# A DLRM tower on one core: how the ids of nine one-hot features reach all partitions, and the order of work up to the first pair of features

## The chip, the cores and the metric

The kernel runs on one NeuronCore of a Trainium2 chip. Its metric is the device time of one launch in microseconds (us), lower is better; the time quoted is the median of several executions. Five engines work side by side and meet only at semaphores: TensorE (PE in the rows: matmuls, and transposes by a matmul with the identity), VectorE (DVE), ScalarE (ACT), GpSimd (POOL) and SyncE (SP), which here only issues transfers. SBUF is the on-chip memory, PSUM the memory that TensorE writes into.

## The reference, cut to what matters

A batch of 512 rows has 26 ids and one dense vector of 128 numbers each. Every id picks a row of its own table; all pairs of the 27 vectors are multiplied, and three dense layers follow.

```python
e = jnp.stack([tbl_0[ids[:, 0]], ..., tbl_25[ids[:, 25]]], axis=1)      # 512 x 26 x 128
combined = jnp.concatenate([dense[:, None, :], e], axis=1)               # 512 x 27 x 128
interactions = jnp.einsum('bfd,bgd->bfg', combined, combined)
flat = interactions[:, iu, ju]                                           # 351 pairs
h = jnp.concatenate([dense, flat, dense], axis=1)
h = jnp.maximum(h @ W_top1 + b_top1, 0.0)
h = jnp.maximum(h @ W_top2 + b_top2, 0.0)
y = h @ W_top3
```

## The kernel before, in words

The batch is cut into four tiles of 128 rows. The embedding rows come in three ways.

*Gathers.* 17 features are fetched by indirect transfers that GpSimd issues: four for feature 20 (`single_rows`, L344) and 64 for the sixteen features of `SIXTEEN` (`rows`, L351). Each of the 64 is one chunk of 128 rows; four chunks make a group, which TensorE transposes into `xps` (L694). Tile t needs groups 4t to 4t+3, so the last tile needs the last gather. `rows` is a ring of 32 chunks: gather c waits for the PE group that held chunk c-32.

*One-hot matmuls.* Nine features have tables of only 1000 rows (`ONEHOT_FEATURES`, counted here 0 to 8). SP loads each table into `table`, a ring of 4. ScalarE rounds it to `table_hi` (L379) and again into the PSUM tensor `mps` (L382); VectorE subtracts the two into `table_lo` (L535, announced by `lo_ready`). VectorE compares the ids with the row numbers (L550), eight comparisons of a unit, into the ring `onehot`, and TensorE multiplies `table_hi` and `table_lo` by the result (L665, L666). Feature 0 is unit 0 and goes alone, its table in two halves (L371, L374, L531; matmuls at L641 and L646). Features 1 and 2 are unit 1, 3 and 4 unit 2, 5 and 6 unit 3, 7 and 8 unit 4. Part of unit 4 is put off to `rest` stages.

*The dense vector* is loaded and copied.

The comparisons need the ids of a feature on all 125 partitions. The kernel loads them as nine rows (`oh_ids_i`), casts them to f16 (L523), and TensorE spreads them with a matmul against `pick`, a matrix of ones and zeros that VectorE makes from the identity (L517). ScalarE then copies the spread ids from PSUM to `ids_sb` as int16 (L362). The nine features go in six pieces (`IDS_PIECES`); pieces 0 to 4 (features 0 to 6) are spread ahead of unit 0, piece 5 (features 7 and 8) behind it. Piece 4 takes the same two banks, `xps[:, 2:4]`, as piece 1, and unit 1 takes them next; `IDS_BEFORE` makes TensorE wait ahead of a unit until ScalarE has copied a piece out.

After the one-hot units, every engine follows the list `STAGES`: parts of the pair products (L731), remaining groups, transposes of the pairs (L748), and the layers (L770, L774, L796, L806), tile by tile. Order is written out by hand; each engine works strictly in the order of its code.

Of the kernel before, what the change touches and what calls it, by code (L numbers as in the profile page):

```python
# [5 lines left out]
BATCH, DIM = 512, 128  # L6
P = 128
# [18 lines left out]
N_ALONE = 1  # L26
# [30 lines left out]
IDS_PIECES = [(0, 1), (1, 3), (3, 4), (4, 5), (5, 7), (7, 9)]  # L57
# [6 lines left out]
IDS_BEFORE = {("unit", 1): 5, ("unit", 2): 6}  # L64
IDS_FIRST, IDS_COPIES = (2, 3), {0: (4, 5)}
DENSE_BEHIND, DENSE_UNIT = 4, 1
# [60 lines left out]
def build(nc, dense, gather_ids, onehot_ids, tables, single_table, sixteen_tables, w_dense, w_pairs, b1, w2, b2, w3, out):  # L127
# [6 lines left out]
    with ExitStack() as ctx:  # L134
# [15 lines left out]
        oh_ids_i = sb("oh_ids_i", [N_ONEHOT, BATCH], i32)  # L150
        oh_ids = sb("oh_ids", [N_ONEHOT, BATCH], f16)
        pick = sb("pick", [N_ONEHOT, N_ONEHOT, P], f16)
# [36 lines left out]
        ids_home = [(gps[:, 0:1], 0), (xps[:, 2:4], 0), (gps[:, 1:2], 0), (xps[:, 1:2], 0), (xps[:, 2:4], 2), (gps[:, 0:2], 3)]  # L189
# [9 lines left out]
        ids_spread, ids_ready = sem("ids_spread"), sem("ids_ready")  # L199
# [100 lines left out]
        def _(sp):  # L300
            sp.dma_start(gidx[:], gather_ids).then_inc(gidx_loaded, 16)
            for n in range(N_ONEHOT):
# [9 lines left out]
                else:  # L312
                    sp.dma_start(table[0:ROW_PARTS_MAIN, r], rows_of[0:ROW_PARTS_MAIN]).then_inc(table_loaded[r], 16)
                    sp.dma_start(table[ROW_PARTS_MAIN:, r], rows_of[ROW_PARTS_MAIN:]).then_inc(table_loaded[r], 16)
                if n == DENSE_BEHIND:
                    sp.dma_start(dense_t[:], dense).then_inc(dense_loaded, 16)
# [39 lines left out]
        def _(act):  # L356
# [9 lines left out]
            def split_high(n):  # L366

                if n < N_ALONE:
# [5 lines left out]
                    nc.scalar.copy(high[:, 0:HALF_ROWS * DIM].bitcast(f32r), table[:, n, first]).then_inc(half_high, 1)  # L374
                act.wait_ge(table_loaded[n % TABLE_RING], 32 * (n // TABLE_RING + 1))
# [32 lines left out]
            copy_ids(1)  # L408
            split_high(0)
            for piece in IDS_FIRST:  # L410
                copy_ids(piece)
# [85 lines left out]
        def _(dve):  # L497
# [19 lines left out]
            nc.vector.tensor_copy(pick[:], ident[0:N_ONEHOT, 0:N_ONEHOT].unsqueeze(2).to_broadcast(  # L517
                [N_ONEHOT, N_ONEHOT, P])).then_inc(pick_ready, 1)
# [6 lines left out]

            def split_low(n):

                if n < N_ALONE:
                    first = slice(0, HALF_ROWS)
                    dve.wait_ge(half_high, n + 1)  # L530
                    nc.vector.tensor_tensor(table_lo[:, n, first], table[:, n, first], high[:, 0:HALF_ROWS * DIM].rearrange(  # L531
                        "p (k d) -> p k d", d=DIM), ALU.subtract).then_inc(half_lo, 1)
# [6 lines left out]
            for u, unit in enumerate(UNITS):  # L539
                dve.wait_ge(ids_ready, 1 + next(i for i, (_, end) in enumerate(IDS_PIECES) if unit[-1] < end))  # L540
                if 0 < u < N_ALONE:
                    split_low(u)
# [331 lines left out]
```

## Time and profile before

| what | value |
|---|---|
| median of 3 runs | 106.66 us (106.34 to 107.16) |
| the profiled execution, its own time | 105.67 us |
| span of the profiled execution, first to last instruction | 103.9 us |
| TensorE busy | 92.1 us (89%) |
| VectorE busy | 52.3 us (50%) |
| ScalarE busy | 47.9 us (46%) |
| GpSimd busy | 69.0 us (66%), 78 instructions |
| bytes moved by DMA | 11.38 MB, mean 109 GB/s |
| mean granted TensorE clock | 0.967 |

The span is 1.8 us shorter than the execution's own time: that is what lies around the instructions. A granted clock of 1.00 is the full 2.4 GHz, 0.50 is 1.2 GHz. Times in the rows below count from the start of the span.

### The profile page before, as it was taken

To read this page: it belongs to the slowest core of one execution; us is meant where nothing else is said; L and a number is where in the kernel's file an instruction comes from. 1 tells how busy PE (TensorE), PEld (TensorE's weight loads), DVE (VectorE), ACT (ScalarE), POOL (GpSimd) and SP (SyncE) were. 2 spreads that over 40 slices of the span, in tenths; PEclk is the share of its full clock that TensorE was granted. 3 is DMA by queue.
4 is the path that set the end of the run, shared out by engine and by line. 5 is a ranking of instruction groups with operands and counts; after the bars stand their busy time and mean duration, and the time that the engine had idled before them with its cause. 6 is when DMAs were issued, how large, how long until landed. Compare 5 with 4: busy or idle time off the path is not lost.

```text
span 103.9 us, 3361 instructions
## 1 busy us (share of the span) xinstructions
PE 92.1 (89%) x1489; PEld 76.1 (73%) x1489; DVE 52.3 (50%) x98; ACT 47.9 (46%) x78; POOL 69.0 (66%) x78
## 2 busy tenths in 40 slices
PE   0499949999999999999997599999999998968992
PEld 0117817788888888999885498998898997824970
DVE  5568969989879998930043203611107220107311
ACT  4289699675984974520146010541235122224030
POOL 5777777778778777777777777777777777700000
PEclk9999995899999999999999957999999999999999
DMA  1799999989999962122222122222222212210000
GB/s 34 205 247 249 216 226 225 232 211 241 230 250 234 215 205 76 46 50 60 58 54 57 50 57 55 52 50 55 52 63 60 63 54 57 51 32 0 0 6 1
DMA packets 4799, 11.38 MB, mean 109 GB/s; under 512 B 1935, under 2 KB 1935, under 8 KB 4784
## 3 DMA queue, kind: packets, MB, share of 16 engines
q1 hardware_dynamic: 2590, 6.68, 26.0%
q0 software_dynamic: 2176, 4.46, 17.8%
q8 instruction: 12, 0.20, 0.9%
q10 hardware_dynamic: 18, 0.02, 0.1%
q14 instruction: 3, 0.02, 0.1%
HBM read 11.15 MB, written 0.00 MB: 107 GB/s over the span
## 4 chain that ended last, share of the span: by engine, by line
PE 66%; DMA 12%; POOL 6%; issue 5%; ACT 4%; DVE 3%; SPq 2%; DVEq 0%
PE xps L665 10%; PE xps L666 9%; DMA table<-tbl 8%; POOL rows L351 6%; PE gps L731 6%; PE mps L774 6%; PE xps L694 6%; PE mps L796 6%; PE gps L665 5%; PE gps L666 5%; PE xps L731 4%; PE gps L786 3%; DMA rows<-sixteen_tables,row_of 2%; PE mps L770 2%; DMA gidx<-gather_ids 2%
## 5 line engine op out<-in xcount | busy, mean ns | idle before, releaser
L351 POOL DMA_INDIRECT rows<-sixteen_tables,row_of x64 | 63.3, 989 | 19.5 <-issue 18.3
L550 DVE TENSOR_SCALAR onehot<-ids_sb,row_id 125x1024 fp32r<-125x1024 int16 (+1 forms) x40 | 25.4, 696 | 1.5 <-ACT ids_sb L362 1.5
L665 PE MATMUL xps<-onehot,table_hi 125*128 125x512 f32 (+1 forms) x48 | 18.2, 389 | 1.4 <-ACT ids_sb L362 1.4
L666 PE MATMUL xps<-onehot,table_lo 125*128 125x512 f32 (+1 forms) x48 | 17.4, 372 | 0.0
L391 ACT COPY xt<-xps 128x512 f32<-128x512 f32 (+2 forms) x17 | 9.3, 570 | 15.2 <-PE xps L694 15.2
L598 DVE TENSOR_SCALAR h<-mps,b_sb 128x128 f32<-128x128 f32 x10 | 3.5, 349 | 20.5 <-PE mps L774 12.9
L665 PEld LDWEIGHTS xps<-onehot,table_hi 125*128 125x128 f32 x48 | 9.7, 202 | 3.5 <-ACT ids_sb L362 1.9
L535 DVE TENSOR_TENSOR table_lo<-table,mps 125x1024 fp32r<-125x1024 f32 (+1 forms) x9 | 10.4, 1159 | 2.9 <-ACT mps L382 2.9
L774 PE MATMUL mps<-pairs_t,wp 117*128 117x128 f32 x72 | 10.9, 290 | 0.4 <-DVE pairs_t L587 0.4
L666 PEld LDWEIGHTS xps<-onehot,table_lo 125*128 125x128 f32 x48 | 9.6, 201 | 1.4
L694 PE MATMUL xps<-ident,rows 128*128 128x128 f32 x64 | 9.5, 277 | 1.0 <-DMA rows<-sixteen_tables,row_of 1.0
L665 PE MATMUL gps<-onehot,table_hi 125*128 125x512 f32 (+1 forms) x32 | 10.3, 342 | 0.0
L774 PEld LDWEIGHTS mps<-pairs_t,wp 117*128 117x128 f32 x72 | 9.6, 203 | 0.7 <-DVE pairs_t L587 0.6
L666 PE MATMUL gps<-onehot,table_lo 125*128 125x512 f32 (+1 forms) x32 | 10.1, 336 | 0.0
L382 ACT CAST mps<-table 125x1024 fp32r<-125x1024 f32 (+1 forms) x9 | 8.8, 977 | 2.4 <-DVE table_lo L535 2.4
L379 ACT CAST table_hi<-table 125x1024 fp32r<-125x1024 f32 (+1 forms) x9 | 9.3, 1030 | 0.8 <-DMA table<-tbl 0.8
L452 ACT ACTIVATE h<-mps,b_sb 128x128 f32<-128x128 f32 x10 | 3.7, 367 | 12.1 <-PE mps L774 10.2
L694 PEld LDWEIGHTS xps<-ident,rows 128*128 128x128 f32 x64 | 7.2, 141 | 2.5 <-issue 1.4
L731 PE MATMUL xps<-xt 128*27 128x27 f32 x512 | 6.8, 199 | 1.8 <-issue 1.1
L796 PE MATMUL mps<-h,w_sb 128*128 128x128 f32 x64 | 8.3, 279 | 0.1
L568 DVE STREAM_TRANSPOSE z<-gps 128x288 f32<-128x288 f32 x6 | 2.4, 455 | 11.4 <-PE gps L731 11.4
L731 PEld LDWEIGHTS xps<-xt 128*27 128x27 f32 x512 | 5.7, 111 | 3.3 <-issue 1.5
(71 smaller groups left out, 112.9 us busy)
## 6 DMA issues: line engine op xcount, KB each, us to landing
table<-tbl SPq DMA_DIRECT2D x8, 480.0 KB
rows<-sixteen_tables,row_of POOLq DMA_INDIRECT x64, 4.9
wp<-w_pairs SPq DMA_DIRECT2D x1, 702.0 KB
wd<-w_dense SPq DMA_DIRECT2D x1, 512.0 KB, 9.5
w_sb<-w SPq DMA_DIRECT2D x1, 512.0 KB
table<-tbl SPq DMA_DIRECT2D x2, 240.0 KB
dense_t<-dense SPq DMA_DIRECT2D x1, 256.0 KB, 9.8
table<-tbl SPq DMA_DIRECT2D x8, 20.0 KB
```

Of the source, the lines that this page charges most:

```text
L351: nc.gpsimd.indirect_dma_start(rows[:, c % ROWS_RING, :], None, sixteen_tables, bass.IndirectOffsetOnAxis(ap=row_of[:, c:c + 1], axis=0),) ...
L379: nc.scalar.copy(table_hi[:, n % SPLIT_RING, first:], table[:, n % TABLE_RING, first:]).then_inc(hi_ready, 1)
L382: nc.scalar.copy(high[:, first * DIM:].bitcast(f32r), table[:, n % TABLE_RING, first:]).then_inc(high_ready, 1)
L391: nc.scalar.copy(xt[:, t].rearrange("d (s q) m -> d q s m", q=Q)[:, q:q + nq, :, SIXTEEN_SLOT:SIXTEEN_SLOT + 16], home[:, 0, 0:item[2] * P ...
L535: nc.vector.tensor_tensor(table_lo[:, n % SPLIT_RING, first:], table[:, n % TABLE_RING, first:], high[:, first * DIM:].rearrange("p (k d) ...
L550: nc.vector.tensor_scalar(onehot[:, step % ONEHOT_RING, 0:width], ids_of(u), row_id[:, k:k + 1], None, ALU.is_equal).then_inc(onehot_dve, 1)
L665: nc.tensor.matmul(o, table_hi[:, r, k, :], ids, start=(k == 0 and (x == 0 or u < LAST_UNIT)), stop=False)
L666: last = nc.tensor.matmul(o, table_lo[:, r, k, :], ids, start=False, stop=(k == ROWS_PER_PART - 1 and (x > 0 or u < LAST_UNIT)))
L694: last = nc.tensor.transpose(home[:, 0, x * P:(x + 1) * P], rows[:, (item[1] + x) % ROWS_RING, :], ident[:])
L731: last = nc.tensor.matmul(products(t)[s * Q:s * Q + N_SLOTS, q // Q_PER_BANK, c:c + N_SLOTS], x, x, start=True, stop=True)
L774: last = nc.tensor.matmul(o, wp[:, c, cols], pairs_t[:, c, :], start=False, stop=(c == K_CHUNKS - 1))
L796: last = nc.tensor.matmul(o, w2_sb[:, k, n * P:(n + 1) * P], h1[:, k, 0:P], start=(k == 0), stop=(k == N1 - 1))
```

## The change

Four things change together.

1. The nine rows of ids are prepared on the host as int16 and loaded as such.
2. Features 7 and 8 are no longer spread by TensorE. A transfer of SP, issued behind table 5, reads their 1024 ids once for each of 128 partitions and writes them to `ids_sb` (2 KB for each partition, 256 KB). VectorE waits for it ahead of unit 4.
3. Features 5 and 6 (piece 4) are spread behind unit 0, into the two banks of `gps`, so piece 4 no longer uses the banks of unit 1. TensorE waits for piece 4 ahead of unit 2, for piece 3 ahead of the transposes of feature 20, and no longer for a piece ahead of unit 1. `pick` is made in two parts, 5 columns of 128 before the ids and 2 later.
4. ScalarE and VectorE get another order up to unit 1.

```diff
-IDS_PIECES = [(0, 1), (1, 3), (3, 4), (4, 5), (5, 7), (7, 9)]
+IDS_PIECES = [(0, 1), (1, 3), (3, 4), (4, 5), (5, 7)]
+IDS_BY_DMA = (7, 9)
+EARLY_PICKS, N_PICKS = 5, 7
-IDS_BEFORE = {("unit", 1): 5, ("unit", 2): 6}
-IDS_FIRST, IDS_COPIES = (2, 3), {0: (4, 5)}
-DENSE_BEHIND, DENSE_UNIT = 4, 1
+IDS_BEFORE = {("single",): 4, ("unit", 2): 5}
+IDS_COPIES = {0: (2, 3, 4)}
+DENSE_BEHIND, DENSE_UNIT, IDS_BEHIND = 4, 1, 5
...
-        ids_home = [(gps[:, 0:1], 0), (xps[:, 2:4], 0), (gps[:, 1:2], 0), (xps[:, 1:2], 0), (xps[:, 2:4], 2), (gps[:, 0:2], 3)]
+        ids_home = [(gps[:, 0:1], 0), (xps[:, 2:4], 0), (gps[:, 1:2], 0), (xps[:, 1:2], 0), (gps[:, 0:2], 3)]
...
+                if n == IDS_BEHIND:
+                    first, end = IDS_BY_DMA
+                    sp.dma_start(ids_sb[:, first:end, :], onehot_ids[first:end].rearrange("f b -> (f b)").unsqueeze(0).to_broadcast(
+                        [P, (end - first) * BATCH])).then_inc(ids_loaded, 16)
...
                     nc.scalar.copy(high[:, 0:HALF_ROWS * DIM].bitcast(f32r), table[:, n, first]).then_inc(half_high, 1)
+                    copy_ids(1)
...
             copy_ids(0)
-            copy_ids(1)
             split_high(0)
-            for piece in IDS_FIRST:
-                copy_ids(piece)
...
+            make_picks(0, EARLY_PICKS)
...
             for u, unit in enumerate(UNITS):
-                dve.wait_ge(ids_ready, 1 + next(i for i, (_, end) in enumerate(IDS_PIECES) if unit[-1] < end))
-                if 0 < u < N_ALONE:
-                    split_low(u)
+                if unit[-1] < IDS_BY_DMA[0]:
+                    dve.wait_ge(ids_ready, 1 + next(i for i, (_, end) in enumerate(IDS_PIECES) if unit[-1] < end))
+                else:
+                    dve.wait_ge(ids_loaded, 16)
                 width = len(unit) * BATCH
                 for k in range(ROWS_PER_PART):
                     if u == 0 and k == HALF_ROWS:
-                        split_low(0)
+                        half_split_low(0)
+                        make_picks(EARLY_PICKS, N_PICKS)
...
-                    if u >= N_ALONE and k < len(unit):
-                        split_low(unit[k])
+
+                    x = k - 1 if u == N_ALONE else k
+                    if u >= N_ALONE and 0 <= x < len(unit):
+                        split_low(unit[x])
+                if u == 0:
+                    split_low(0)
...
-            for piece in range(5):
+            for piece in range(4):
                 spread_ids(piece)
             pe.wait_ge(masks_made, 2)
             for i, item in enumerate(FIRST_ITEMS):
                 fill_xps(i)
                 if item == ("unit", 0):
-                    spread_ids(5)
+                    pe.wait_ge(pick_ready, 2)
+                    spread_ids(4)
```

ScalarE's order from its second copy of ids (features 1 and 2, 125x1024) to the copy of unit 0, before. `table_loaded2` is the landing of the table of feature 2:

```order
L362 CAST ids_sb<-xps 125x1024 [waits ids_spread]
L371 CAST table_hi<-table 125x512 [waits half_loaded0]
L374 CAST mps<-table 125x512
L379 CAST table_hi<-table 125x512 [waits table_loaded0]
L382 CAST mps<-table 125x512
L362 CAST ids_sb<-gps 125x512 [waits ids_spread]
L362 CAST ids_sb<-xps 125x512 [waits ids_spread]
L379 CAST table_hi<-table 125x1024 [waits table_loaded1]
L382 CAST mps<-table 125x1024 [waits lo_ready]
L379 CAST table_hi<-table 125x1024 [waits table_loaded2]
L382 CAST mps<-table 125x1024 [waits lo_ready]
L362 CAST ids_sb<-xps 125x1024 [waits ids_spread]
```

The same stretch of the changed kernel:

```order
L378 CAST table_hi<-table 125x512 [waits half_loaded0]
L381 CAST mps<-table 125x512
L369 CAST ids_sb<-xps 125x1024 [waits ids_spread]
L387 CAST table_hi<-table 125x512 [waits table_loaded0]
L390 CAST mps<-table 125x512
L387 CAST table_hi<-table 125x1024 [waits table_loaded1]
L390 CAST mps<-table 125x1024 [waits lo_ready]
L387 CAST table_hi<-table 125x1024 [waits table_loaded2]
L390 CAST mps<-table 125x1024 [waits lo_ready]
L369 CAST ids_sb<-gps 125x512 [waits ids_spread]
L369 CAST ids_sb<-xps 125x512 [waits ids_spread]
L369 CAST ids_sb<-gps 125x1024 [waits ids_spread]
```

The copy of 1024 ids moved behind the first half of table 0, and the two copies of 512 ids, which stood ahead of table 1, now stand behind table 2.

TensorE between the second half of unit 0 and the first matmul of unit 1, before:

```order
L646 MATMUL xps<-onehot,table_lo 128x512 x3
L702 MATMUL gps<-oh_ids,pick 128x512 [waits ids_ready]
L702 MATMUL gps<-oh_ids,pick 128x512
L665 MATMUL xps<-onehot,table_hi 128x512 [waits onehot_dve,lo_ready,ids_ready]
L666 MATMUL xps<-onehot,table_lo 128x512
```

and in the changed kernel:

```order
L661 MATMUL xps<-onehot,table_lo 128x512 x3
L717 MATMUL gps<-oh_ids,pick 128x512 [waits ids_ready,pick_ready]
L717 MATMUL gps<-oh_ids,pick 128x512
L680 MATMUL xps<-onehot,table_hi 128x512 [waits onehot_dve,lo_ready]
L681 MATMUL xps<-onehot,table_lo 128x512
```

Unit 1 has lost its wait for `ids_ready`. The two spreading matmuls ahead of it keep theirs: they wait until the third piece of ids has been copied out of `gps`.

## Rows read from the trace of the kernel before

**Rows 1.** Timeline of GpSimd: start us, us, instruction, idle before and releaser.
```profile
2.97 1.15 POOL L344 DMA_INDIRECT single_rows<-tbl,gidx  x1 [0.68 <-DMA gidx<-gather_ids]
...
8.40 0.94 POOL L351 DMA_INDIRECT rows<-sixteen_tables,row_of  x1 [0.30 <-issue]
...
32.51 1.41 POOL L351 DMA_INDIRECT rows<-sixteen_tables,row_of  x1 [0.30 <-issue]
...
89.99 0.94 POOL L351 DMA_INDIRECT rows<-sixteen_tables,row_of  x1 [0.30 <-issue]
```

**Rows 2.** Waits of GpSimd: waiter, releaser, us in total, times, longest.
```profile
POOL rows L351 <- issue: 18.3, 60, 0.3
POOL rows L351 <- PE xps L694: 1.2, 4, 0.3
```

**Rows 3.** Page, costliest groups: busy us, mean ns of one, idle before.
```profile
L351 POOL DMA_INDIRECT rows<-sixteen_tables,row_of x64 | 63.3, 989 | 19.5 <-issue 18.3
```

**Rows 4.** Chain that ended last, near its end: start us, us, what.
```profile
87.49 0.94 POOL rows L351
...
88.73 2.57 DMA rows<-sixteen_tables,row_of
...
91.44 0.52 PE xps L694 x3
...
92.76 0.31 PE xps L694
...
102.11 0.26 ACT table L473
```

**Rows 5.** Timeline of TensorE, the two groups that waited for gathers.
```profile
87.70 0.63 PE L694 MATMUL xps<-ident,rows 128*128 128x128 f32 x4 [0.50 <-DMA rows<-sixteen_tables,row_of]
...
91.44 0.52 PE L694 MATMUL xps<-ident,rows 128*128 128x128 f32 x3 [0.46 <-DMA rows<-sixteen_tables,row_of]
```

**Rows 6.** Timeline of ScalarE ahead of unit 1.
```profile
9.08 0.59 ACT L362 CAST ids_sb<-xps 125x512 int16<-125x512 f32 x1
...
12.37 1.05 ACT L379 CAST table_hi<-table 125x1024 fp32r<-125x1024 f32 x1 [0.79 <-DMA table<-tbl]
13.32 1.01 ACT L382 CAST mps<-table 125x1024 fp32r<-125x1024 f32 x1
14.27 1.00 ACT L362 CAST ids_sb<-xps 125x1024 int16<-125x1024 f32 x1
```

**Rows 7.** Timeline of VectorE.
```profile
2.17 1.33 DVE L517 CAST pick<-ident 9x1152 f16<-9x1152 f32 x1
...
14.36 1.22 DVE L535 TENSOR_TENSOR table_lo<-table,mps 125x1024 fp32r<-125x1024 f32 x1 [0.86 <-ACT mps L382]
...
32.35 4.73 DVE L550 TENSOR_SCALAR onehot<-ids_sb,row_id 125x1024 fp32r<-125x1024 int16 x7
```

**Rows 8.** Timeline of TensorE around the end of unit 0 and the start of unit 1.
```profile
12.63 1.07 PE L646 MATMUL xps<-onehot,table_lo 125*128 125x512 f32 x4
13.64 0.60 PE L702 MATMUL gps<-oh_ids,pick 9*128 9x512 f16 x2
...
15.69 0.76 PE L665 MATMUL xps<-onehot,table_hi 125*128 125x512 f32 x1 [1.45 <-ACT ids_sb L362]
```

**Rows 9.** Chain in unit 1: start us, us, what.
```profile
18.58 0.43 PE xps L665
...
19.34 0.23 PE xps L665
```

**Rows 10.** Busy time by stretches of 1 us and of 5 us: PE, PEld, DVE, ACT, POOL, then PEclk, DMA share, GB/s.
```profile
16.00:17.00 1.00, 1.00 (x3) 0.81 (x3) 1.00 (x3) 1.00 (x2) 0.70 (x2) 0.50 1.00 232
...
35.00:40.00 5.00, 5.00 (x24) 4.14 (x23) 4.63 (x7) 3.56 (x4) 3.78 (x5) 1.00 0.65 184
```

**Rows 11.** Timeline of SP: issues of the main parts of tables 5 and 6.
```profile
12.86 0.33 SPq L313 DMA_DIRECT2D table<-tbl  x1
...
15.61 0.33 SPq L313 DMA_DIRECT2D table<-tbl  x1
```

More of the change, by code:

```diff
@@ L149, in build @@
         rows = sb("rows", [P, ROWS_RING, DIM])
-        oh_ids_i = sb("oh_ids_i", [N_ONEHOT, BATCH], i32)
+        oh_ids_i = sb("oh_ids_i", [N_ONEHOT, BATCH], mybir.dt.int16)
         oh_ids = sb("oh_ids", [N_ONEHOT, BATCH], f16)
-        pick = sb("pick", [N_ONEHOT, N_ONEHOT, P], f16)
+        pick = sb("pick", [N_ONEHOT, N_PICKS, P], f16)
         ids_sb = sb("ids_sb", [P, N_ONEHOT, BATCH], mybir.dt.int16)
@@ L198, in build @@
         oh_ids_loaded, oh_ids_ready, pick_ready = sem("oh_ids_loaded"), sem("oh_ids_ready"), sem("pick_ready")
-        ids_spread, ids_ready = sem("ids_spread"), sem("ids_ready")
+        ids_spread, ids_ready, ids_loaded = sem("ids_spread"), sem("ids_ready"), sem("ids_loaded")
         table_loaded = [sem(f"table_loaded{i}") for i in range(TABLE_RING)]
@@ L516, in _, with make_picks @@
             dve.wait_ge(masks_made, 1)
-            nc.vector.tensor_copy(pick[:], ident[0:N_ONEHOT, 0:N_ONEHOT].unsqueeze(2).to_broadcast(
-                [N_ONEHOT, N_ONEHOT, P])).then_inc(pick_ready, 1)
+            def make_picks(first, end):
+                nc.vector.tensor_copy(pick[:, first:end], ident[0:N_ONEHOT, first:end].unsqueeze(2).to_broadcast(
+                    [N_ONEHOT, end - first, P])).then_inc(pick_ready, 1)
+            make_picks(0, EARLY_PICKS)
             dve.wait_ge(base_step, 5)
@@ L524, in _, with half_split_low @@
             dve.wait_ge(row_id_ready, 1)
-            def split_low(n):
[L528 to L532, printed above, removed]
+            def half_split_low(n):
+                first = slice(0, HALF_ROWS)
+                dve.wait_ge(half_high, n + 1)
+                nc.vector.tensor_tensor(table_lo[:, n, first], table[:, n, first], high[:, 0:HALF_ROWS * DIM].rearrange(
+                    "p (k d) -> p k d", d=DIM), ALU.subtract).then_inc(half_lo, 1)
+            def split_low(n):
                 dve.wait_ge(high_ready, n + 1)
@@ L856 @@
     gather_ids = dram("gather_ids", np.concatenate([single_ids, sixteen_ids], axis=1))
-    onehot_ids = dram("onehot_ids", ids[:, ONEHOT_FEATURES].T)
+    onehot_ids = dram("onehot_ids", np.ascontiguousarray(ids[:, ONEHOT_FEATURES].T).view(np.int16)[:, ::2])
     dense = dram("dense", np.asarray(inputs["r_dense_features"]).reshape(TILES, P, DIM).transpose(2, 0, 1))
```

## Prediction

> **What bounds the kernel now.** The page first makes TensorE the suspect: 92.1 us busy out of a span of 103.9 us. The chain that ended last says something else about its end. Read backwards, the last result waits for layers that need the last chunk (a transpose at 92.76), the three chunks before it at 91.44, and these wait for a gather's landing [rows 4]. Ahead of that the chain stands on GpSimd, issue after issue back to 80 us, one of which is shown [rows 4].
>
> So the second view is GpSimd's own timeline. It issues 68 gathers, the first at 2.97, the last at 89.99 [rows 1]. An undisturbed one takes 0.94 us, and the next follows after 0.30 us. The waits show no break: of 64 gathers of `rows`, 60 had only that 0.30 ahead of them, and the four put down to a matmul had 0.3 each, 1.2 in all, which is the same gap [rows 2]. The work that such a gather waits for is a group transposed 32 gathers ago, long done. **GpSimd therefore never waits for TensorE after 2.97.** The train is 67 steps from 2.97 to 89.99, 1.30 us each; at the undisturbed 0.94 + 0.30 it would take 83.1 us and end its last issue at 86.1. The other 3.9 us are stretched issues: 64 x (0.989 - 0.94) = 3.1 us in `rows` [rows 3], the rest mostly in the four for feature 20.
>
> The third view is TensorE where the two meet. It waited for gathers twice, 0.50 us at 87.70 and 0.46 us at 91.44 [rows 5]. So TensorE reaches the end 0.96 us ahead of the gathers, and from there 12 us of dependent work are left [rows 4], in which nothing of the head takes part. A TensorE that is earlier gains nothing at the end; one that is later by up to 0.96 us loses nothing.
>
> The fourth view is the head, where the change is. TensorE ends unit 0 and the spreading of features 7 and 8 near 14.2 and stands still until 15.69, when unit 1 starts; the releaser named is ScalarE's copy of ids [rows 8], which ends at 15.27 [rows 6]. But two waits end there almost together: table 2 lands and ScalarE starts on it at 12.37, after 0.79 us of idle time, its second rounding ends at 14.33 [rows 6], and VectorE's subtraction runs from 14.36 to 15.58 [rows 7]. Unit 1 needs that one too. Behind the pause the granted clock is 0.50 (1.2 GHz) [rows 10], matmuls go by at 0.43 us each instead of 0.23 until 19.34 [rows 9].
>
> **The change part by part.**
>
> *Unit 1 loses its wait for the ids.* The next thing late is `lo_ready` for table 2 at 15.58, with the landing of table 2 behind it. Nothing that the change touches stands ahead of table 2 in SP's queue, so I keep 12.37. TensorE gains at most 15.69 - 15.58 = 0.1 us there.
>
> *The spreading ahead of unit 1.* The two matmuls of piece 4 wait for the copy of the third piece. ScalarE did that copy ahead of the fourth, at 9.08 [rows 6]; now it stands behind the second rounding of table 2: 14.33 + 0.59 = 14.9. Two matmuls that took 0.60 us before [rows 8], or 0.86 at 0.43 each when the clock is low, end at 15.5 to 15.8. So unit 1 starts between 15.6 and 15.8: **-0.1 to +0.1 us**, against 15.69.
>
> *The clock.* TensorE spread seven features ahead of unit 0 and now spreads five; VectorE's `pick` shrinks from 1152 to 640 columns, 1.33 x 640/1152 = 0.74 us, so that start moves up by some 0.5 us; ScalarE has 1.0 us of id copies less ahead of the first half table [rows 6], and VectorE's comparisons of unit 0 no longer stand behind the second half subtraction (about half of 1.22 us) [rows 7]. Unit 0 may end some 2 us earlier, near 11 to 12, and with table 2 fixed, that becomes idle time in front of 14.9. The low clock behind a pause costs here some 8 matmuls from 15.69 to 19.34 [rows 8, 9], 8 x 0.20 = 1.6 us. It may be given back in part (the low stretch begins earlier and ends earlier) or be paid twice. From 0 to twice the price, TensorE moves by -1.6 to +1.6 us. I take 0, the nearest row being that the price is already paid.
>
> On this the Trainium skill has a rule, TensorE: Matmul & The Clock Gate, HAM oscillation: a wait long enough lets the array be throttled again, and the next work starts cold. The trace agrees, 0.50 behind the pause. By it alone, the longer pause would speak against this change.
>
> *Copies of ids.* ScalarE copied 2 x 1024 ids behind table 2, and now 2 x 512 + 1024: 2 x 0.59 + 1.00 = 2.2 us against 2.0. Piece 4 ends at 16.5; it is wanted only ahead of unit 2, behind the 32 matmuls of unit 1 (7.4 us and more at 0.23 each). Hidden.
>
> *The transfer of 256 KB.* It is issued behind table 5, at about 12.86 + 0.7 = 13.6 [rows 11], and wanted by VectorE ahead of unit 4, in the run of comparisons that began at 32.35 [rows 7]: at least 18 us of cover, and queued behind it on VectorE would be the tables 7 and 8. At 232 GB/s, the rate of the full stretch [rows 10], it takes 1.1 us of all DMA engines. Everything of SP behind it lands up to 1.1 us later; this queue runs dry in the stretch 35 to 40, whose DMA share is 0.65 [rows 10], and the weights behind the tables are wanted only behind VectorE's last comparisons, later than 32.35 + 4.73 = 37.1. Cost 0; uncovered it would be 1.1 us. SP's issue of table 6 waits until 15.61 [rows 11], so 0.35 us of issuing fits ahead of it.
>
> *GpSimd's train.* This is the only term that reaches the end. The first gather waits for its ids, not for anything changed. It took 1.15 us while VectorE made `pick` (2.17 to 3.50); with `pick` done by 2.91 it can be 0.94: **-0.2 us** [rows 1, 7]. The longest one took 1.41 and began 0.16 us after a run of comparisons [rows 1, 7]. Comparisons keep their number, but their starts shift and a second cast of `pick` (some 0.3 us) is added. One more such hit costs 0.47, one less gives 0.47. Range of the term: -0.7 to +0.6.
>
> The Trainium skill (SBUF — State Buffer, Who interferes with whom) says why a shorter cast can help GpSimd: some VectorE operations take a port pair that GpSimd needs to write descriptors, and hold it for the whole instruction. The rows fit it.
>
> **Sum**, against the profiled execution: 105.67 - 0.2 = 105.5 us. The median of the three runs stands 1.0 us higher than that execution (106.66); on that scale 106.66 - 0.2 = 106.5.
>
> **The rivals.**
>
> *TensorE's lead passes through to the end.* If GpSimd had slack, a head without the low clock and with unit 1 earlier would give up to 1.6 + 0.1 = 1.7 us: 105.0. For it speaks only TensorE's 89% busy and the share of the chain on it; against it, 68 issues without a break and two waits for gathers right before the end. It also needs table 2 or the clock to come out better than I take them. Chance 0.08.
>
> *GpSimd's train shortens by more than counted.* The stretch above undisturbed issues is 3.9 us. If the other spacing of VectorE's work takes away a third of it, 1.3 us go: 105.4. Against it: all comparisons behind 16 us, where most of them lie, stay as they are. Chance 0.05.
>
> *Slower: TensorE falls behind the gathers.* The pause ahead of unit 1 grows from 1.5 to 3 us or more and the low clock is paid twice, +1.6, and the spreading adds 0.1. Of 1.7 us, 0.96 are absorbed at 87.70 and 91.44, 0.8 reach the end: 107.4. This decides from 0.96 us of delay on; more than 1% needs 2.1 us. Chance 0.12, a third of it beyond 1%.
>
> *The change does not do what it says:* unit 1 starts no earlier, since table 2 holds it. That is the forecast itself, with the end held by GpSimd. Chance 0.75.
>
> **How the numbers follow.** Predicted is the likeliest, 106.5. The forecast with its train term spans 106.0 to 107.2; the slower case at 107.4 and the faster ones near 105.0 to 105.4 lie outside or at the edge. With 2 in 10 left out, the range is 105.7 to 107.3, in which the spread of the three runs before (0.8 us) has room too. About 1%, 1.07 us, is what a measurement of this kernel can tell from no change. Faster by over 1%: of the two faster rivals' 0.13 some 0.03 stays within 1%, and the forecast's low edge adds 0.02, so 0.12. Slower by over 1%: a third of 0.12, and 0.03 for the forecast's high edge, so 0.07. Within: the other 0.81.
>
> **What would show it.** Right: GpSimd's first gather near 2.97 and its last at 89.5 to 90.3, with 0.3 gaps throughout; the chain through gathers ahead of 91; table 2's first rounding at 12.37 with longer idle time ahead of it; unit 1 at 15.6 to 15.8 behind the spreading; unit 4's comparisons without a wait. Wrong: a last gather before 89, a wait of GpSimd's for a transpose longer than 0.3, a TensorE that reaches the last groups with no wait, a second stretch of clock 0.50 before 25, or a span that follows unit 1's start.

## The result, and the profile after

The changed kernel took 108.68 us (median of 7 executions, 107.71 to 111.3) against 106.66 us before. Three of the seven, the profiled one of 111.23 us among them, ran in a slow state with a lower granted clock (0.922 to 0.938 against 0.952 in the other four), so the ratios here and below compare fast executions only. The ratio is **1.0135, 95% interval 1.0089 to 1.0182**, and a second comparison gave 1.0259 (1.0208 to 1.0311). Both say slower, by 1.4% and by 2.6%; their intervals do not overlap, and why the two differ is not settled. The forecast was 106.5 us with a range of 105.7 to 107.3, and 0.07 for slower by over 1%.

| | before | after | after, second profile |
|---|---|---|---|
| span of the profiled execution | 103.9 us | 109.5 us | 108.1 us |
| TensorE busy | 92.1 us | 92.7 us | 91.6 us |
| GpSimd busy | 69.0 us | 71.9 us | 71.5 us |
| unit 1 starts on TensorE | 15.69 | 14.27 | 14.41 |
| unit 2 starts on TensorE | 25.02 | 22.02 | 23.73 |
| last gather issued | 89.99 | 92.87 | 92.34 |
| transposes of the last group's first three chunks | 91.44 | 96.32 | 94.99 |

The second profile of the changed kernel (r1_after below) is of an execution of 109.81 us. Sizes are taken from both.

GpSimd's timeline of the changed kernel (start, duration, idle before and releaser), the answer to [rows 1]:

```profile
2.93 1.11 POOL L351 DMA_INDIRECT single_rows<-tbl,gidx  x1 [0.64 <-DMA gidx<-gather_ids]
...
5.72 1.18 POOL L351 DMA_INDIRECT single_rows<-tbl,gidx  x1 [0.30 <-issue]
7.21 3.70 POOL L351 DMA_INDIRECT single_rows<-tbl,gidx  x1 [0.30 <-issue]
11.21 1.49 POOL L358 DMA_INDIRECT rows<-sixteen_tables,row_of  x1 [0.30 <-issue]
...
92.87 0.94 POOL L358 DMA_INDIRECT rows<-sixteen_tables,row_of  x1 [0.30 <-issue]
```

The gaps are 0.30 us as before: GpSimd still waits for nobody. But one gather, the fourth, takes 3.70 us instead of 0.94. Before, it was:

```profile
7.16 0.94 POOL L344 DMA_INDIRECT single_rows<-tbl,gidx  x1 [0.30 <-issue]
```

That alone moves the train by 2.8 us, and the last issue stands at 92.87 against 89.99. VectorE's timeline in the same stretch, the answer to [rows 7]:

```profile
7.00 0.28 DVE L524 CAST pick<-ident 9x256 f16<-9x256 f32 x1
7.20 1.66 DVE L561 TENSOR_SCALAR onehot<-ids_sb,row_id 125x512 fp32r<-125x512 int16 x4
8.78 0.67 DVE L544 TENSOR_TENSOR table_lo<-table,mps 125x512 fp32r<-125x512 f32 x1
9.38 1.40 DVE L561 TENSOR_SCALAR onehot<-ids_sb,row_id 125x1024 fp32r<-125x1024 int16 x2
10.71 1.20 DVE L544 TENSOR_TENSOR table_lo<-table,mps 125x1024 fp32r<-125x1024 f32 x1
```

The new small cast stands at 7.00, ahead of the comparisons. The stalled gather starts with them (7.21 against 7.20) and ends at 10.91, behind the last comparison of the run. The second profile shows the same loss spread over several gathers:

```profile
7.05 2.07 POOL L351 DMA_INDIRECT single_rows<-tbl,gidx  x1 [0.30 <-issue]
9.43 2.32 POOL L358 DMA_INDIRECT rows<-sixteen_tables,row_of  x1 [0.31 <-issue]
12.05 1.49 POOL L358 DMA_INDIRECT rows<-sixteen_tables,row_of  x1 [0.30 <-issue]
```

The head on TensorE and ScalarE, the answer to [rows 6, 8]. First ScalarE, then TensorE, of the changed kernel:

```profile
10.91 1.05 ACT L387 CAST table_hi<-table 125x1024 fp32r<-125x1024 f32 x1 [0.41 <-DMA table<-tbl]
11.94 1.02 ACT L390 CAST mps<-table 125x1024 fp32r<-125x1024 f32 x1
12.89 0.58 ACT L369 CAST ids_sb<-gps 125x512 int16<-125x512 f32 x1
```

```profile
13.62 0.59 PE L717 MATMUL gps<-oh_ids,pick 9*128 9x512 f16 x2 [2.16 <-ACT ids_sb L369]
14.27 0.50 PE L680 MATMUL xps<-onehot,table_hi 125*128 125x512 f32 x1
...
22.02 0.48 PE L680 MATMUL gps<-onehot,table_hi 125*128 125x512 f32 x1
```

Before, unit 2 started here:

```profile
25.02 0.48 PE L665 MATMUL gps<-onehot,table_hi 125*128 125x512 f32 x1
```

In this pair of profiles table 2 is taken up at 10.91 instead of 12.37, unit 1 starts 1.4 us earlier and unit 2 3.0 us earlier. But most of the other 1.6 us is the clock, which was full here and 0.50 behind the pause in the profile of before, and the second profiles turn it round. These are the stretches from 14 to 20 us of the kernel before (r5_before below) and of the changed kernel (r1_after):

```profile
14.00:20.00 6.00, 5.54 (x24) 4.12 (x24) 6.00 (x9) 5.64 (x6) 4.78 (x5) 1.00 0.99 236
```

```profile
14.00:20.00 6.00, 5.94 (x20) 4.48 (x19) 6.00 (x9) 5.40 (x7) 4.78 (x5) 0.72 0.98 233
```

There the kernel before starts unit 1 at 15.19 and unit 2 at 23.27, the changed one 14.41 and 23.73: earlier at unit 1, later at unit 2. In the first profile TensorE has its three us of lead, and gives all of it back in waits for gathers:

```profile
39.08 0.63 PE L709 MATMUL xps<-ident,rows 128*128 128x128 f32 x4 [0.91 <-DMA rows<-sixteen_tables,row_of]
...
55.73 0.66 PE L709 MATMUL xps<-ident,rows 128*128 128x128 f32 x4 [3.01 <-DMA rows<-sixteen_tables,row_of]
...
90.55 0.63 PE L709 MATMUL xps<-ident,rows 128*128 128x128 f32 x4 [0.29 <-DMA rows<-sixteen_tables,row_of]
...
96.32 0.52 PE L709 MATMUL xps<-ident,rows 128*128 128x128 f32 x3 [2.49 <-DMA rows<-sixteen_tables,row_of]
```

It waited 6.7 us for gathers in four places, where the kernel before waited 0.96 us in two [rows 5], and 3.2 us in two in its second profile. The chain now stands 42% on GpSimd and 32% on TensorE; before it stood 66% on TensorE and 6% on GpSimd. The chain near its end, the answer to [rows 4]:

```profile
91.62 4.56 DMA rows<-sixteen_tables,row_of
...
96.32 0.52 PE xps L709 x3
...
98.19 0.88 PE xps L747 x64
```

and the granted clock in the tail (stretch, length, busy times, then PEclk, DMA share, GB/s):

```profile
98.00:100.00 2.00, 1.81 (x66) 0.78 (x66) 0.85 (x2) 0.43 (x2) 0.00 (x0) 0.59 0.00 0
100.00:102.00 2.00, 1.97 (x8) 1.37 (x7) 1.37 (x5) 1.25 (x4) 0.00 (x0) 0.56 0.00 0
```

Before, in the same part of the work:

```profile
98.00:100.00 2.00, 1.91 (x16) 1.65 (x15) 0.61 (x2) 0.63 (x2) 0.00 (x0) 1.00 0.00 0
```

So the 5.6 us between the two profiled spans are: 91.62 - 88.73 = 2.9 us of later issue, 4.56 - 2.57 = 2.0 us of later landing, and (109.5 - 96.32) - (103.9 - 91.44) = 0.7 us of a tail that begins behind a wait and runs partly at 1.2 GHz, where the same tail before ran at full clock. In the second profile (108.1) it is 2.4 (issue at 91.09), 1.2 (landing 3.76) and 0.6. The later landing varies without the change too: r2_picks_early below landed its last gather 4.32 us after issue and was no slower than before in the timing.

### The profile page after: what moved, and what is told of

It is laid out like the page before. It is cut to its first block, busy times and chain, and to the rows that moved or that the text cites. A ratio compares the mean times of both kernels' runs of the same rounds, so it can differ in the third digit from the quotient of the medians.

```text
span 109.5 us, 3360 instructions
## 1 busy us (share of the span) xinstructions
PE 92.7 (85%) x1487; PEld 76.8 (70%) x1487; DVE 51.7 (47%) x99; ACT 47.6 (44%) x77; POOL 71.9 (66%) x78
## 4 chain that ended last, share of the span: by engine, by line
POOL 42%; PE 32%; issue 14%; DMA 8%; DVE 1%; ACT 0%
POOL rows L358 36%; PE mps L790 7%; DMA rows<-sixteen_tables,row_of 6%; POOL single_rows L351 6%; PE mps L812 5%; PE xps L747 4%; PE xps L709 4%; PE gps L802 3%; PE gps L747 3%; PE mps L786 3%; PE mps L822 2%; DMA gidx<-gather_ids 2%; PE mps L764 1%; PE xps L764 1%; DVE pairs_t L602 1%
## 5 line engine op out<-in xcount | busy, mean ns | idle before, releaser
L680 PE MATMUL xps<-onehot,table_hi 125*128 125x512 f32 (+1 forms) x48 | 17.2, 368 | 0.1
L681 PE MATMUL xps<-onehot,table_lo 125*128 125x512 f32 (+1 forms) x48 | 16.5, 354 | 0.0
L709 PE MATMUL xps<-ident,rows 128*128 128x128 f32 x64 | 10.0, 279 | 6.7 <-DMA rows<-sixteen_tables,row_of 6.7
L790 PE MATMUL mps<-pairs_t,wp 117*128 117x128 f32 x72 | 11.7, 305 | 0.2 <-DVE pairs_t L602 0.2
L790 PEld LDWEIGHTS mps<-pairs_t,wp 117*128 117x128 f32 x72 | 10.5, 219 | 0.6 <-DVE pairs_t L602 0.5
L680 PEld LDWEIGHTS xps<-onehot,table_hi 125*128 125x128 f32 x48 | 9.0, 188 | 1.9 <-DVE table_lo L544 0.6
L681 PEld LDWEIGHTS xps<-onehot,table_lo 125*128 125x128 f32 x48 | 9.1, 189 | 1.2
L747 PE MATMUL xps<-xt 128*27 128x27 f32 x512 | 7.4, 208 | 1.8 <-issue 1.3
L747 PEld LDWEIGHTS xps<-xt 128*27 128x27 f32 x512 | 6.2, 120 | 3.3 <-issue 2.2
```

The lines of the kernel that those rows point to most:

```text
L680: nc.tensor.matmul(o, table_hi[:, r, k, :], ids, start=(k == 0 and (x == 0 or u < LAST_UNIT)), stop=False)
L681: last = nc.tensor.matmul(o, table_lo[:, r, k, :], ids, start=False, stop=(k == ROWS_PER_PART - 1 and (x > 0 or u < LAST_UNIT)))
L709: last = nc.tensor.transpose(home[:, 0, x * P:(x + 1) * P], rows[:, (item[1] + x) % ROWS_RING, :], ident[:])
L747: last = nc.tensor.matmul(products(t)[s * Q:s * Q + N_SLOTS, q // Q_PER_BANK, c:c + N_SLOTS], x, x, start=True, stop=True)
L790: last = nc.tensor.matmul(o, wp[:, c, cols], pairs_t[:, c, :], start=False, stop=(c == K_CHUNKS - 1))
```

## The experiments

Ratios are to the kernel before, timed on the same chip, with their 95% intervals. The last column is what the profile says of GpSimd: the two longest of the gathers that start between 6.5 and 13 us, in order of time, and the start of the last one.

| kernel | ratio | two longest gathers; last issue |
|---|---|---|
| r1_after | 1.0259 (1.0208 to 1.0311) | 2.07, 2.32; 92.34 |
| r2_picks_early | 1.0004 (0.9956 to 1.0052) | 1.08, 1.18; 89.74 |
| r3_low_first | 1.0257 (1.0214 to 1.0301) | 3.85, 1.49; 93.70 |
| r4_before_xfer | 0.9998 (0.9967 to 1.0028) | 1.05, 1.45; 90.05 |
| r5_before | 0.9987 (0.9960 to 1.0014) | 1.05, 1.45; 90.06 |
| r6_pick_act | 1.0093 (1.0048 to 1.0137) | 1.08, 1.19; 90.12 |
| r7_before_cast | 1.0242 (1.0138 to 1.0347) | 3.00, 1.49; 92.14 |
| r8_f32_copy | 1.0270 (1.0154 to 1.0387) | 2.48, 2.32; 92.28 |
| r9_pick_ahead | 1.0168 (1.0081 to 1.0255) | 2.08, 2.31; 91.69 |
| r10_plain_copy | 1.0126 (1.0059 to 1.0193) | 1.14, 2.62; 91.08 |
| r11_before_64 | 0.9617 (0.9540 to 0.9694) | 1.24, 1.49; 87.30 |
| r12_early_64 | 0.9538 (0.9463 to 0.9614) | 1.08, 1.19; 86.40 |
| r13_memset | 1.0189 (1.0085 to 1.0293) | 2.95, 1.48; 92.02 |
| r14_fifth_compare | 0.9995 (0.9934 to 1.0056) | 1.05, 1.18; 89.72 |
| r15_cast_in_gap | 0.9976 (0.9935 to 1.0018) | 1.01, 1.45; 90.09 |
| r16_late_pick | 1.0040 (0.9987 to 1.0092) | 1.19, 1.28; 89.98 |

### Which part of the change costs

**r1_after**: no edit.

> The changed kernel once more, as the base of the others on this chip. Theory A (VectorE's closely packed work stretches one early gather, GpSimd's train ends later): span near 106 to 107 us, one gather before 12 us of 3 us or more instead of 0.94, the last gather issued 2 to 3 us later than 89.99. Theory B (the 256 KB transfer delays the gathers' landings): all gathers issue in time, only landings are late, and 107.7 us or more all the same.

One gather of 3 us or more was expected; it came as 2.07, 2.32 and 1.49. The train ended 2.4 us late. The stall is there again, and its form varies between executions.

**r2_picks_early**, one cast less in the packed stretch:

```diff
-EARLY_PICKS, N_PICKS = 5, 7
+EARLY_PICKS, N_PICKS = 7, 7
...
                         half_split_low(0)
-                        make_picks(EARLY_PICKS, N_PICKS)
```

> The changed kernel, with all seven pick columns made early and no second cast between VectorE's subtraction and the comparisons of unit 0. Theory A in its narrow form (the small cast catches the fourth gather at 7.2 us): the fourth gather is back to about 1 us, the last gather issues near 90, 1.3 to 3 us faster than the changed kernel. If it is the comparisons that catch it: the fourth gather stays above 2 us and the time is the same. Theory B: the same time as the changed kernel.

GpSimd's timeline of this kernel:

```profile
7.15 1.08 POOL L351 DMA_INDIRECT single_rows<-tbl,gidx  x1 [0.30 <-issue]
8.54 1.18 POOL L358 DMA_INDIRECT rows<-sixteen_tables,row_of  x1 [0.31 <-issue]
...
89.74 0.94 POOL L358 DMA_INDIRECT rows<-sixteen_tables,row_of  x1 [0.30 <-issue]
```

The comparisons stand where they stood (7.24 against 7.20), the second cast is gone, the stall is gone, and with it the whole loss: 1.0004. The rest of the change is worth nothing at the end. This kernel starts unit 1 at 14.79 but unit 2 at 24.16, behind the 23.27 of r5_before, so it has no lead left there.

**r3_low_first**: the second subtraction back ahead of comparisons 4 to 7, the cast still directly ahead of them.

```diff
                         half_split_low(0)
+                        split_low(0)
                         make_picks(EARLY_PICKS, N_PICKS)
...
-                if u == 0:
-                    split_low(0)
```

> The changed kernel, with the second subtraction of table 0 back ahead of comparisons 4 to 7 of unit 0. It moves these comparisons away from the start of the fourth gather by 0.7 us or more. Theory A, comparisons: the fourth gather is shorter, the train ends 1 to 3 us earlier, TensorE's unit 1 starts at most 0.5 us later, which is hidden; time 106 to 107 us. Theory B: no faster than the changed kernel.

The earlier end of the train that was expected did not come. The fourth gather was undisturbed (0.95), but the next took 3.85, with the cast at 8.30. The stall moved with the cast.

**r4_before_xfer**: the kernel before with a transfer of 256 KB added behind table 5.

```diff
+                if n == 5:
+                    sp.dma_start(spare[:, 0, :], onehot_ids[7:8].rearrange("f b -> (f b)").unsqueeze(0).to_broadcast([P, BATCH])).then_inc(spare_loaded, 16)
```

> The kernel before, with only the transfer added: 256 KB, the ids of one feature read once per partition, issued behind table 5 into a tile that nothing reads. Its result is used nowhere. Theory A: same time as before within 0.3 us, the last gather issued near 90. Theory B: slower by 1 to 2 us, gathers land later.

0.9998. The transfer costs nothing, as forecast, and theory B is out. In the changed kernel it landed 9.4 us after its issue at 12.65, some 12 us before VectorE wanted it.

**r5_before**: the kernel before once more.

> The kernel before once more, for a second profile. GpSimd's train should repeat (last gather issued at 89.99 within 0.2 us, the gather at 7.16 near 0.94). If the landing of the last gathers is what varies between executions, it takes more than 2.57 us here and the span is 104 to 105.5; if it does not vary, the span is 103.9 again.

The train repeated to 0.1 us (90.06). The span was 105.0, 1.1 us longer than in the first profile: the group of four at 88.11 waited for a gather that took 2.90 us to land, and the eight matmuls of L796 behind that wait took 1.71 us on the chain, where eight of the same in the first profile were busy for 1.06. This is most of the 1.0 us between the first profile and the median.

**r6_pick_act**: the second part of `pick` made by ScalarE.

```diff
             split_high(0)
+            act.wait_ge(masks_made, 1)
+            nc.scalar.copy(pick[:, EARLY_PICKS:N_PICKS], ident[0:N_ONEHOT, EARLY_PICKS:N_PICKS].unsqueeze(2).to_broadcast(
+                [N_ONEHOT, N_PICKS - EARLY_PICKS, P])).then_inc(pick_ready, 1)
...
                         half_split_low(0)
-                        make_picks(EARLY_PICKS, N_PICKS)
```

> The changed kernel, with the second part of pick made by ScalarE while it waits for table 1, so that VectorE goes from its subtraction straight to the comparisons. Theory A (the small cast on VectorE starts the stall): the gathers at 7.2 and 8.5 take 0.9 to 1.3 us, the last gather issues at 89.5 to 90.2, time as before within 0.5%. Rival (the earlier comparisons themselves): gathers of 2 us or more remain, 1.5% to 2.5% slower than before.

No stall (1.08, 1.19, last issue 90.12), but 1.0093 rather than within 0.5%. ScalarE took up table 1 at 9.53 and table 2 at 12.38, so TensorE's unit 1 started at 15.65 and unit 2 at 25.04, the latest of all, and its last groups were 0.3 to 0.4 us behind those of r5_before. ScalarE's own copy was over at 7.96; it then waited 1.57 us for table 1 to land, and why that landed later is not settled. So the stall is gone here, but a loss of 0.9% is left that it does not explain.

### What about the small cast does it

**r7_before_cast**: the kernel before, one dead cast added.

```diff
                         split_low(0)
+                        nc.vector.tensor_copy(spare[:], ident[0:N_ONEHOT, 5:7].unsqueeze(2).to_broadcast([N_ONEHOT, 2, P]))
```

> The kernel before, with one cast of 9x256 from f32 to f16 added on VectorE between the second subtraction and comparisons 4 to 7, into a tile that nothing reads. Theory A in its strong form (such a cast ahead of closely packed comparisons is enough): one gather that starts at 8.4 or 9.7 takes 2 us or more, the last gather issues 1 to 3 us later, 1% to 2.5% slower. Rival (it takes the changed kernel's closer packing too): the cast costs 0.3 us on VectorE and nothing at the end, same time.

This is the strongest of the set. The result of this cast goes nowhere, and it makes the kernel before 2.4% slower (1.4% to 3.5%). First VectorE, then GpSimd:

```profile
9.31 0.28 DVE L548 CAST spare<-ident 9x256 f16<-9x256 f32 x1
9.51 2.32 DVE L552 TENSOR_SCALAR onehot<-ids_sb,row_id 125x512 fp32r<-125x512 int16 x5
```

```profile
8.41 0.94 POOL L352 DMA_INDIRECT rows<-sixteen_tables,row_of  x1 [0.30 <-issue]
9.66 3.00 POOL L352 DMA_INDIRECT rows<-sixteen_tables,row_of  x1 [0.30 <-issue]
12.96 1.49 POOL L352 DMA_INDIRECT rows<-sixteen_tables,row_of  x1 [0.30 <-issue]
```

The gather starts when the cast is over, yet it takes 3.00 us. Without the cast the same gather takes 1.05, inside the same run of comparisons (r5_before, VectorE, then GpSimd):

```profile
9.30 2.33 DVE L550 TENSOR_SCALAR onehot<-ids_sb,row_id 125x512 fp32r<-125x512 int16 x5
```

```profile
9.64 1.05 POOL L351 DMA_INDIRECT rows<-sixteen_tables,row_of  x1 [0.30 <-issue]
11.00 1.45 POOL L351 DMA_INDIRECT rows<-sixteen_tables,row_of  x1 [0.30 <-issue]
```

The ends tell more than the durations. In r7 the run of comparisons ends at 11.83 and the gather at 12.66, 0.83 us behind it. All eleven gathers of 2 us or more in these kernels end 0.12 to 0.13 or 0.81 to 0.83 us behind the end of a run of comparisons. In r5_before the gather at 9.64 gets through in the middle of the run, and only the one at 11.00, which starts 0.6 us before the run is over, ends 0.82 us behind it.

**r8_f32_copy** and **r10_plain_copy**: r8 is r2_picks_early with a copy from f32 to f32 in the cast's place, r10 the kernel before with a plain copy of 9x128 (this line):

```diff
+                        nc.vector.tensor_copy(spare[:], ident[0:N_ONEHOT, :])
```

> The changed kernel with all picks made early, and in the place of the second cast a copy of the same shape and source that writes f32 instead of f16, into a tile that nothing reads. If any small operation there starts the stall: the fourth gather takes 2 us or more, 2% slower than before. If it is the cast to 2 bytes: 1.1 us and the time of the variant with early picks, 1.000 of before.

> The kernel before, with a plain copy of 9x128 f32 (no repeated column) between the second subtraction and comparisons 4 to 7, into a tile that nothing reads. If any operation from SBUF to SBUF there starts the stall: a gather near 9.65 of 2 us or more, 2% slower or more. If it takes the repeated column of the source: as before, gather 1.05 us, ratio 1.00.

Both stall (2.48 and 2.32; 2.62). The stall needs neither the 2-byte output nor the repeated column. r10 lost 1.3%, less than the 2% expected.

**r9_pick_ahead**: the subtraction stands between cast and comparisons.

```diff
+                        make_picks(EARLY_PICKS, N_PICKS)
                         half_split_low(0)
-                        make_picks(EARLY_PICKS, N_PICKS)
```

> The changed kernel, with the second part of pick made ahead of the first half subtraction instead of behind it, so that the subtraction (which reads PSUM) stands between the cast and comparisons 4 to 7. If the cast must stand directly ahead of the comparisons to start the stall: gathers near 7.1 and 8.5 of 1.0 to 1.3 us, last gather issued near 90, time as before within 0.5%. If any cast in this closely packed stretch does it: one or two gathers of 2 us or more, 2% to 3% slower than before.

It stalls all the same (2.08, 2.31), and VectorE has no idle time between the three:

```profile
6.57 0.28 DVE L524 CAST pick<-ident 9x256 f16<-9x256 f32 x1
6.78 0.66 DVE L538 TENSOR_TENSOR table_lo<-table,mps 125x512 fp32r<-125x512 f32 x1
7.37 1.66 DVE L561 TENSOR_SCALAR onehot<-ids_sb,row_id 125x512 fp32r<-125x512 int16 x4
```

**r13_memset**, **r14_fifth_compare** and **r15_cast_in_gap**: the kernel before, with a memset of 9x256 or a fifth comparison in the place of r7's cast, or with that cast ahead of both subtractions.

```diff
                         split_low(0)
+                        nc.vector.memset(spare[:], 0.0)
```

```diff
                         split_low(0)
+                        nc.vector.tensor_scalar(spare[:], ids_of(u), row_id[:, k:k + 1], None, ALU.is_equal)
```

```diff
+                        nc.vector.tensor_copy(spare[:], ident[0:N_ONEHOT, 5:7].unsqueeze(2).to_broadcast([N_ONEHOT, 2, P]))
                         split_low(0)
```

> The kernel before, with a memset of 9x256 f32 on VectorE (no input) between the second subtraction and comparisons 4 to 7. If any further operation in this stretch starts the stall: the gather near 9.65 takes 2 us or more, last gather issued at 91.5 or later. If it must read SBUF: 1.05 us, last gather near 90.0.

> The kernel before, with a fifth comparison of 125x512 in that place, written to a tile that nothing reads. If one more operation in the packed stretch is enough: a gather of 2 us or more near 9.65. If it takes another kind of operation ahead of the comparisons: as before, 1.0 to 1.5 us for each gather, last gather issued at 90 to 90.5.

> The kernel before, with the cast of 9x256 between the first and the second subtraction of table 0, where VectorE has 0.35 us of idle time for it. If only its being directly ahead of comparisons counts: as before, last gather near 90.0. If any cast ahead of the run does it, with a subtraction between too (as with the pick made ahead of the subtraction): a gather of 2 us or more near 8.4 or 9.65 and the last at 91.5 or later.

The memset, which reads nothing, stalls (2.95; the ratio is of two executions). A fifth comparison does not, though it holds the next one up by 0.40 us and the cast of r7 by 0.20. And the cast in the gap is harmless. Its row and the next show what differs from r9: VectorE is idle behind it.

```profile
7.04 0.28 DVE L547 CAST spare<-ident 9x256 f16<-9x256 f32 x1
7.66 0.69 DVE L532 TENSOR_TENSOR table_lo<-table,mps 125x512 fp32r<-125x512 f32 x1 [0.35 <-ACT mps L375]
```

Its edit placed the cast ahead of the first subtraction, at 7.04, not between the two as its expectation says. So two things differ from r9 at once: behind the cast come two idle gaps (0.35 and 0.34 us), and two subtractions instead of one. That the idle time is what counts is likely, but no run shows it by itself.

**r16_late_pick**: the second part of `pick` behind the subtraction of table 1.

```diff
                         half_split_low(0)
-                        make_picks(EARLY_PICKS, N_PICKS)
...
                         split_low(unit[x])
+                        if (u, x) == (N_ALONE, 0):
+                            make_picks(EARLY_PICKS, N_PICKS)
```

> The changed kernel, with the second part of pick made behind the subtraction of table 1, near 12 us, where only one comparison follows before VectorE waits again. If the stall lasts as long as comparisons follow without a pause: it is under 1 us there, last gather near 90.3, time within 0.7% of before. If the cast costs the same wherever it stands: 2% to 3% slower.

As expected: the gather at 12.51 took 1.28, the last issue 89.98, 1.0040. Behind this cast comes one comparison, which ends at 12.97, and then a subtraction, not a run of them. The gather ends 0.82 us behind it.

### Is the end GpSimd's

**r11_before_64** and **r12_early_64**: the kernel before, and r2_picks_early, without the four gathers of feature 20. SP loads the first 512 rows of its table instead, so feature 20 gets other rows than its ids name, and the results are not those of the reference.

```diff
+                if n == 3:
+                    sp.dma_start(single_rows[:], single_table[0:BATCH].rearrange("(t p) d -> p t d", p=P)).then_inc(single_gathered, 16)
...
-            for t in range(TILES):
-                nc.gpsimd.indirect_dma_start(
-                    single_rows[:, t, :], None, single_table, bass.IndirectOffsetOnAxis(ap=gidx[:, t:t + 1], axis=0),
-                ).then_inc(single_gathered, 16)
...
```

> The kernel before without the four gathers of feature 20: SP loads the first 512 rows of that table instead, behind table 3, so that feature 20 gets other rows than its ids name. GpSimd's train loses four steps, 5.4 us. Theory G (the end hangs on GpSimd's train, TensorE 0.96 us ahead of it): the last gather issues near 84.6 and the span falls by 1 to 2.5 us, then TensorE's own stream is the bound. If TensorE's stream bounds already: no faster by more than 0.5 us. If nothing but the train counted: 5 us faster.

> The changed kernel with early picks (no stall), and without the four gathers of feature 20, as in the other one. Theory G: TensorE's lead of 1 to 2.5 us from the head, hidden so far, shows now: 1 to 2.5 us faster than the kernel before without the four gathers, so 3% to 4% faster than before. Rival (the head's lead is lost on TensorE's own way, by clock or waits): the two without the four gathers take the same time within 0.5 us.

The train ended 2.7 us earlier only (87.30), since its first gather now waited for `row_of` until 4.57. The time fell to 0.9617, more than the 1 to 2.5 us expected, and to 0.9538 for the variant with the changed head; the two spans are 101.6 and 100.2. In neither did TensorE wait for a gather. So with 68 gathers the train holds the end, and with four less TensorE's own stream does.

The other half of theory G, that the head's lead shows now, is not borne out. r12 is ahead at the end (the first three chunks of the last group at 87.76 against 89.20), but not because of its head. Unit 1 starts at 14.63 against 15.37; then the granted clock is 0.63 from 16 to 20 us against 1.00 in r11, and unit 2 starts later. The start of unit 2 in r11, then in r12:

```profile
23.45 0.47 PE L663 MATMUL gps<-onehot,table_hi 125*128 125x512 f32 x1
```

```profile
23.99 0.48 PE L677 MATMUL gps<-onehot,table_hi 125*128 125x512 f32 x1
```

The two are level at 50.4 us and 1.5 us apart at a later group, which starts at 64.47 and at 63.00. Of this, 0.9 us is one gap of TensorE ahead of a few pair products at 57.41 and 56.22, 1.41 us in r11 and 0.50 in r12, for which the trace names no releaser. What shortens it no run shows. No kernel tried here beats the one before with the work complete.

## Why the prediction was wrong, point by point

**The bound: right.** GpSimd never waited for TensorE in any of these kernels beyond its 0.30 us, and the end moved with its last issue: r7 with nothing but a dead cast, r11 and r12 the other way. Only r6 was slower by 0.9% with its last issue in place.

**"A TensorE that is earlier gains nothing at the end": it fits, but is not tested by itself.** In the first profile TensorE led by 3 us at unit 2 and lost all of it in waits, and in every profile with 68 gathers and no stall it waited for gathers, 1.0 to 4.0 us. r2 (1.0004) is no test, since its lead was gone by unit 2. The step took no account of what waiting does: in the changed kernel TensorE waits 6.7 us, and behind the waits it runs in part at 1.2 GHz, which costs 0.7 us in the tail. The Trainium skill has that rule, cited in the prediction for the pause ahead of unit 1 (TensorE: Matmul & The Clock Gate, HAM oscillation). The tail agrees with it in part: the granted clock falls to 0.59 and 0.56 from 98 to 102 us, but it stays at 1.00 for the first 1.7 us behind the wait, until 98. For the longer pause in the head it is borne out in eight of nine profiles (two points below).

**The head: the path right, the size missed.** The spreading did wait for the copy of the third piece, and unit 1 followed it [rows 8]. But "I keep 12.37" for table 2 failed: it was taken up at 10.91 (10.90 in the second profile). Most of this is variation. The kernel before itself took it up at 11.45 in its second profile, with ScalarE busy until then, and among the kernels with the changed head it was 10.89 in r16, 11.52 in r2 and 12.38 in r6, all without a stall. So unit 1 started at 14.27 and 14.41 against 15.69 and 15.19: 0.8 to 1.4 us earlier, not within 0.1.

**The clock's term: taken as 0, for a wrong reason.** "The price is already paid" was read from one profile, and that one was the exception. From 14 to 20 us the mean granted clock is 1.00 in eight of the nine profiles with the head of before, and 0.72 in the one that the prediction had; with the changed head it is 0.72 or 0.73 in eight of nine, and 1.00 in the first profile after. Unit 2 started at 23.27 to 23.64 in the first eight and at 23.66 to 25.04 in the other eight. So the changed head mostly pays a price that the kernel before mostly does not, and the earlier unit 1 is used up by it. At the end this is hidden: r2 pays it and stands at 1.0004.

**Copies of ids, the 256 KB transfer: right.** The copy of piece 4 ended at 15.25 in the first profile, and unit 2 wanted it at 22.02. For the transfer, r4: 0.9998.

**"GpSimd's train": the step that failed.** It was named as the only term that reaches the end, its price was -0.2, and its range -0.7 to +0.6. The -0.2 did not come: the first gather took 1.11 us in both profiles after, and 1.11 in the second profile of before too, with the long cast beside it. More than that, the line "a second cast of `pick` (some 0.3 us) is added. One more such hit costs 0.47" took the longest stretched gather of the trace as the bound of a hit. It measured +2.8 us in one gather of one profile, and 2.4 us over several in the other. In the trace of before no small operation stood directly ahead of a packed run of comparisons, so the trace had no row for it, and the range should have been open on that side. A full bound was in the trace all the same: a run of comparisons of 4.73 us [rows 7], and a gather shut out for all of such a run would be late by about its length.

**The rivals.** The slower one blamed TensorE's clock and a later unit 1. The sign was right, the mechanism not: the delay comes from GpSimd. TensorE was early at unit 1, and its clock behind it, which this rival did name, costs nothing at the end in r2.

## What to carry to other kernels

When one engine issues without a break from start to end, the time is its train, and the first question of any edit elsewhere is what it does to the length of one of its steps; a 0.28 us operation that feeds nothing urgent moved the train by 2.1 us in r7 and by 2.4 to 2.9 us in the changed kernel. One profile on each side was not enough to see the head: the pair that the comparison began with showed three us of lead, and the other profiles show none. In these runs the small operation was harmless where VectorE stood idle behind it (r15, 0.9976) or at the start (r2, 1.0004), and not ahead of a packed run that GpSimd shares. Where a trace lacks a case, the bound of a collision is the whole length of the other engine's run, not the worst collision that happened to be in it.

## What the runs showed of the hardware

A gather of GpSimd that meets a packed run of comparisons on VectorE takes 0.94 to 1.5 us. When a cast, a copy or a memset on 9 partitions, 0.23 to 0.28 us long, stands in that run ahead of comparisons, and VectorE does not pause behind it, one or two gathers take 2.1 to 3.85 us, even one that starts after the small operation has ended (r7). VectorE is not slowed meanwhile: the pair of 1024-wide comparisons behind it took 1.40 us in the stalled kernel and 1.48 in r2. A fifth comparison in that place does nothing, and one subtraction between does not help (r9); with two idle gaps of 0.35 us and two subtractions behind the small operation there is no effect (r15). Where the gather stands to the start of the run does not decide either: stalled ones start from 0.70 us ahead of it (r8) to 0.15 behind it (r7), and r2 and r6, with 0.09 and 0.10 ahead, lie between them and do not stall.

The Trainium skill (SBUF — State Buffer, Who interferes with whom) has the two engines share one pair of ports that is held for a whole instruction and not split. The stalled gathers fit a lock, but one that lasts longer than an instruction: each of them ends only 0.12 or 0.8 us behind the end of a run of comparisons. What makes a short operation hand the lock from comparison to comparison, where without it GpSimd gets in between them, none of these runs shows, and it stays open; so does whether it takes few partitions or a short duration.

The granted clock behind the pause ahead of unit 1 goes with the order of work in the head, and not with the length of one wait alone: it fell to 0.50 in eight of nine profiles with the changed head, where TensorE's last wait ahead of that place was 1.1 to 3.4 us, and in one of nine with the head of before, where it was 0.3 to 1.5 us. Of two waits of 1.14 us, one was followed by a low clock (r12) and one was not (r7).

The time from issue to landing of the last gathers varied between executions from 2.5 us (r3) to 4.56 us at a DMA share of about 0.2, with no edit that explains it.
